# First layer of a two-layer attention kernel: inverse softmax sums by logarithm and exponential on ScalarE with one Newton step on VectorE, and 21 value places for 20

### Which function is being tuned?

```python
normed = hidden_states * jax.lax.rsqrt(var + EPS) * norm_w
q = split_heads(normed @ wq)
k = split_heads(key_value_states @ wk)
v = split_heads(key_value_states @ wv)
scores = jnp.einsum('bhqd,bhkd->bhqk', q, k)
attn = jax.nn.softmax(scores.astype(jnp.float32), axis=-1).astype(scores.dtype)
ctx = jnp.einsum('bhqk,bhkd->bhqd', attn, v)
ctx = ctx.transpose(0, 2, 1, 3).reshape(b, q_len, N_HEADS * D_KV)
return hidden_states + ctx @ wo
```

### What does the change do?

The reciprocal of the sums on DVE goes. In its place ACT computes exp(-ln(sum)) in two passes over 128x256, in its order behind the third and fourth exponentials of pair `n-1` (at the very end of the layer: behind the last exponential), and DVE improves that inverse r by one Newton step, r(2 - sum r), in two operations. The ring of values has 21 places. To find room for it, the two masks of the second layer are loaded into a part of `SP` that isn't in use at that time.

```diff
-    mq, mk = sb("mq32", [P, 2 * P]), sb("mk32", [P, P])
+    mq, mk = room[:, 6144:6144 + 2 * P], room[:, 6144 + 2 * P:6144 + 3 * P]
...
-    VR = 20
+    VR = 21
...
-        rden = sb("rden", [P, LQ])
+        rden, near = sb("rden", [P, LQ]), sb("near", [P, LQ])
...
+            def near_inverse(n):
+
+                act.wait_ge(d_mm, n + 1)
+                after(act, o_ev, n)
+                nc.scalar.activation(rden[:], value_bank(n)[:, LQ:2 * LQ], ACT.Ln).then_inc(den_log, 1)
+                act.wait_ge(den_log, n + 1)
+                nc.scalar.activation(rden[:], rden[:], ACT.Exp, scale=-1.0).then_inc(den_r, 1)
...
                     exps(n - 1, 2)
                     exps(n - 1, 3)
+                if old and n < NP:
+                    near_inverse(n - 2)
...
                     exps(n - 1, 6)
+                if n >= NP:
+                    near_inverse(n - 2)
...
             def weigh(n):
 
-                dve.wait_ge(d_mm, n + 1)
-                nc.vector.reciprocal(rden[:], value_bank(n)[:, LQ:2 * LQ]).then_inc(den_r, 1)
+                den = value_bank(n)[:, LQ:2 * LQ]
                 dve.wait_ge(den_r, n + 1)
+                nc.vector.scalar_tensor_tensor(near[:], den, -1.0, rden[:], ALU.mult, ALU.mult).then_inc(den_near, 1)
+                dve.wait_ge(den_near, n + 1)
+                nc.vector.scalar_tensor_tensor(rden[:], near[:], 2.0, rden[:], ALU.add, ALU.mult).then_inc(den_inv, 1)
+                dve.wait_ge(den_inv, n + 1)
                 after(dve, y_mm, n)
                 nc.vector.tensor_tensor(OA[:], value_bank(n)[:, 0:LQ], rden[:], ALU.mult).then_inc(o_ev, 1)
```

More of the change, by code:

```diff
@@ L336, in layer0_attention @@
         pv, o_ev = sem("pv0"), sem("o_ev")
-        d_mm, den_r = sem("d_mm"), sem("den_r")
+        d_mm, den_log, den_r, den_near, den_inv = sem("d_mm"), sem("den_log"), sem("den_r"), sem("den_near"), sem("den_inv")
         y_mm, y_add = sem("y_mm"), sem("y_add")
```

### Where does the old version spend its time?

One profiled execution on the slowest core, in us unless ns is written; L12 is line 12 of the kernel. 1 busy time (PEld: TensorE's weight loads), 2 busy tenths in 40 slices (PEclk: granted clock), 3 DMA queues, 4 the chain that ended last, 5 costly groups with the idle time before them and its releaser, 6 DMA issues. The chain is left out here.

```text
span 2428.1 us, 42038 instructions
## 1 busy us (share of the span) xinstructions
PE 2321.3 (96%) x15776; PEld 1441.9 (59%) x15776; DVE 1947.7 (80%) x3225; ACT 1742.3 (72%) x2681; POOL 1222.4 (50%) x631
## 2 busy tenths in 40 slices
PE   7999999999999999999999968999999999999997
PEld 5766766767766766667667644544444444444444
DVE  6888888898889888888898885666778877887862
ACT  6777777777777777777777744656777777777774
POOL 2687597696696696696786773321211012011000
PEclk9999999999999999999999987999999999999999
DMA  3000000000000000000000001001000000000001
GB/s 90 14 1 29 14 1 29 15 29 1 15 29 1 15 29 1 15 29 1 1 29 1 1 33 47 1 1 34 25 30 29 1 29 29 1 29 1 1 1 28
DMA packets 26918, 43.24 MB, mean 18 GB/s; under 512 B 3032, under 2 KB 24032, under 8 KB 24672
## 3 DMA queue, kind: packets, MB, share of 16 engines
q1 hardware_dynamic: 26720, 40.56, 4.9%
HBM read 25.87 MB, written 14.68 MB: 17 GB/s over the span
## 5 line engine op out<-in xcount | busy, mean ns | idle before, releaser
L1787 DVE TENSOR_REDUCE la_mxc<-la_ring 128x1 f32<-128x402 f32 x1024 | 536.1, 570 | 139.4 <-PE la_ring L1421 127.2
L725 ACT ACTIVATE SP<-SP 128x1024 f32<-128x1024 f32 (+1 forms) x448 | 441.9, 1010 | 228.4 <-DVE SP L848 228.1
L1617 ACT ACTIVATE la_pT<-la_st 128x1024 f32<-128x1024 f32 (+1 forms) x448 | 454.1, 1025 | 144.1 <-PE la_st L1451 110.7
L718 ACT COPY SP<-S 128x512 f32<-128x512 f32 (+1 forms) x832 | 469.3, 592 | 81.6 <-PE S L498 49.2
L836 DVE TENSOR_TENSOR mxk<-S,mxk 128x512 f32<-128x512 f32 (+1 forms) x704 | 484.3, 688 | 53.8 <-ACT SP L718 6.7
L848 DVE TENSOR_TENSOR SP<-SP,pM 128x1024 f32<-128x1024 f32 (+1 forms) x448 | 499.3, 1134 | 0.7 <-PE pM L560 0.7
L543 PE MATMUL pO<-SP,V 128*64 128x256 f32 x3276 | 397.0, 386 | 15.4 <-DVE OA L856 15.4
L414 POOL TENSOR_TENSOR acc<-SP 128x2048 f32<-128x2048 f32 x63 | 290.0, 4604 | 233.1 <-ACT SP L725 231.9
L496 PE MATMUL S<-qh,cTh 128*128 128x512 f32 (+1 forms) x832 | 344.8, 414 | 1.3 <-DVE mxk L836 1.3
L418 POOL TENSOR_TENSOR acc<-SP,acc 128x2048 f32<-128x2048 f32 x63 | 288.2, 4574 | 107.7 <-ACT SP L725 106.4
L498 PE MATMUL S<-qh,cTl 128*128 128x512 f32 (+1 forms) x832 | 327.8, 394 | 0.0
(11 more groups left out here) (236 smaller groups left out, 3187.5 us busy)
## 6 DMA issues: line engine op xcount, KB each, us to landing
kv_scratch<-kv SPq DMA_DIRECT2D x8, 1664.0 KB, 5.4
la_kvb<-kv_scratch SPq DMA_DIRECT2D x8, 1664.0 KB, 7.0
ctx_tok<-in_ctx SPq DMA_DIRECT2D x8, 768.0 KB
out<-xs SPq DMA_DIRECT2D x4, 256.0 KB, 2.3
xs<-in_x SPq DMA_DIRECT2D x1, 896.0 KB, 9.1
SP<-in_L_xattn_wq SPq DMA_DIRECT2D x1, 512.0 KB, 3.8
SP<-in_L_xattn_wk SPq DMA_DIRECT2D x1, 512.0 KB, 4.6
V<-in_L_xattn_wv SPq DMA_DIRECT2D x1, 512.0 KB, 6.4
```

Source lines behind the costliest of these rows:

```text
L718: nc.scalar.copy(SP[0:w, n % NB, tile_slot(t), :], ring[(KT * n + t) % RING][0:w, :]).then_inc(s_ev, 1)
L725: nc.scalar.activation(tiles, tiles, ACT.Exp).then_inc(ex, 1)
L1617: nc.scalar.activation(pT[0:w, i % 3, :], st[i % 2][0:w, :], ACT.Exp).then_inc(ex, 1)
L1787: nc.vector.reduce_max(mxc[:, c % 2, qt, j, k:k + 1], bank(("M", c, m))[:, 0:CH], AX.X).then_inc(r_dve, 1)
```

### What were the times without the change?

| | |
|---|---|
| Time, median of 3 | 2435.09 us |
| The profiled execution's own time, and its span | 2429.99 us, 2428.1 us |
| PE busy in the span | 2321.3 us (96%) |
| DVE busy | 1947.7 us (80%) |
| ACT busy | 1742.3 us (72%) |
| POOL busy | 1222.4 us (50%) |
| Granted TensorE clock, mean | 0.989 of full speed |

### Faster or slower?

Change in run time: +9.1%.

The kernel after the change took 2661.2 us (median of 4 runs, 2638.82 to 2666.69) against 2434.81 us before: 226.4 us more, a ratio of 1.0913 with a 95% interval of 1.0874 to 1.0951. The prediction said 2415 us. The profiled execution took 2666.69 us.

The account below looks back on a forecast made before the run. TensorE, busy 1263.05 of 1300 us, paces the first layer, leaving at most about 37 us to win. OA's wait (10 us) and the 21st value place (10 us) take 20 from 2435, giving 2415 us, between 2396 and 2432.

Parts of the forecast that it names:

- the price of the two VectorE operations: First layer, each pair of heads: two 128x256 operations cost about 0.85 us, replacing a 1748 ns reciprocal.
- the sum: Predicted total gain: 10 us from TensorE's wait for OA plus 10 us from the 21st value place, together 20 us.
- ScalarE's passes: Two 128x256 passes on ScalarE per pair, estimated at 0.4 us each, 0.85 us a pair with the hand-over.
- the pairs where ScalarE is the later engine: First-layer pairs in which VectorE was expected to wait for ScalarE's inverse, so that little is won.
- the other side that the forecast named: ScalarE passes of 0.6 us or more delay score copies; OA 0.3 us later in some 40 pairs, about 2447 us.
- The exchange of the reciprocal: First layer: replacing VectorE's reciprocal was to take 10 us off TensorE's 15.4 us wait for OA.
- The places alone: The 21st value place was to remove the V copy's 15 waits, 35.9 us in all, and gain 10 us.
- the wait of the transposes: Transposes of the maxima wait 0.66 us behind the delayed V copy; 15 such waits were to make the 10 us.
- the 10 that were counted on it: 10 us of TensorE's 15.4 us wait for OA, counted as won since the saving is not passed on everywhere.
- 57 forecast: VectorE was to save 0.9 us in each of 64 pairs, 57 us in all.

### Why was the prediction wrong?

The forecast was 2415 us with a 0.82 chance of faster; the kernel took 2661.2 us.

**The main cause.** The second operation of the Newton step, `rden = (near + 2) * rden`, takes both tensors from SBUF, and such a VectorE operation stands still while a GpSimd instruction that reads SBUF runs. GpSimd's 4.6 us addition of exponentials begins about a microsecond before it in 60 of the 64 pairs. The operation took 3633 ns on the mean in place of 424 ns, 232.5 us over 64 pairs. With that one intermediate put in PSUM, and the same instructions in the same order, the kernel took 2405.03 us; with GpSimd's 4.6 us additions cut into pieces of 1.3 us, and both tensors still in SBUF, it took 2428.54 us; and one unused multiply with two SBUF tensors in the kernel before cost 220.1 us by itself.

**The step that failed** is the price of the two VectorE operations, set at 0.85 us "by the multiply of 425 ns beside it". That multiply reads one tensor from PSUM, as does the reciprocal that was removed. The first new operation does too and took 423 ns. The second does not. The profile before showed how long GpSimd's additions are (4604 and 4574 ns), and the reciprocal ran beside them unharmed, so the danger lay in the new operand's place and not in any busy share. That trace even held one such case, at the end of the layer, where VectorE takes over half of an addition (its lines L864 and L869):

```profile
1437.19 2.38 POOL L432 TENSOR_TENSOR acc<-SP 128x1024 f32<-128x1024 f32 x1
1438.15 2.49 DVE L864 TENSOR_TENSOR acc<-SP 128x1024 f32<-128x1024 f32 x1
1443.34 1.21 DVE L869 TENSOR_TENSOR acc<-SP,acc 128x1024 f32<-128x1024 f32 x1
```

Both VectorE additions take two tensors from SBUF. The first, begun during a GpSimd addition, took 2.49 us; the second, with GpSimd idle, took 1.21 us for the same shape. The rule on two SBUF inputs in the Trainium skill, "SBUF — State Buffer", section "Who interferes with whom", would have raised it, and the runs agree: with one tensor from SBUF the operation took at most 427 ns beside GpSimd, with two it ended 0.27 to 0.30 us after GpSimd's instruction in each of 62 pairs.

**Why the loss was as large as it was.** `OA` gates the values of the next pair into the bank `pO`, so the wait went straight to TensorE, which paces this layer: its wait for `OA` rose from 15.4 to 185.2 us. A second part was not in the sum at all. TensorE's busy time rose by 2406.6 - 2321.3 = 85.3 us for the same 15776 matmuls. From 100 to 1500 us the granted clock was 0.93 of full speed on the mean; from 100 to 1400 us of the kernel before it was 1.00. The windows of the kernel after, around one such wait (the figure behind the five engines is the granted clock), show why:

```profile
560.00:563.00 3.00, 2.99 (x13) 2.08 (x12) 2.14 (x3) 2.97 (x7) 2.29 (x1) 1.00 0.00 0
563.00:566.00 3.00, 0.00 (x0) 0.00 (x0) 2.97 (x3) 0.77 (x2) 2.27 (x1) 1.00 0.01 3
566.00:569.00 3.00, 2.84 (x16) 1.78 (x16) 3.00 (x5) 1.16 (x2) 0.00 (x0) 0.63 0.00 0
569.00:572.00 3.00, 3.00 (x17) 2.11 (x15) 2.30 (x4) 2.28 (x4) 1.96 (x1) 0.80 0.00 0
572.00:585.00 13.00, 13.00 (x81) 9.44 (x81) 9.99 (x14) 8.78 (x15) 12.53 (x8) 1.00 0.01 1
```

TensorE does nothing from 563 to 566 us. In the next three microseconds the granted clock is 0.63 (partly the lower level, 1.2 GHz), then 0.80, and then again 1.00, the 2.4 GHz level. The 16 value matmuls right behind the wait took 3.14 us, the same 16 at full clock 1.95 us. Idle time of TensorE rose by (2664.9 - 2406.6) - 106.8 = 151.5 us, and with the 85.3 us of slower work this is the whole 236.8 us between the two profiled spans. The division of the loss into these two parts is read from the two traces; no run changed the clock alone. That the clock came back with the wait is measured: in the run with GpSimd's additions cut in four, TensorE waited 21.5 us for `OA` and was busy 2319.4 us.

**The other terms.** ScalarE's passes took 410 and 418 ns, for 0.4 us estimated. VectorE does wait for them in 51 of the 64 pairs (23.2 us in all), as foreseen for the pairs where ScalarE is the later engine, and the other side that the forecast named, passes of 0.6 us each and 2447 us, did not come about. The exchange of the reciprocal was worth having once no operation had two SBUF tensors: the kernel with PSUM intermediate and 21 places was 2432.53 - 2405.03 = 27.5 us faster than before, where the sum said 20. That the two lie so near is in part luck, as both terms were off. The places alone (2426.01 us) were worth 6.5 us, for 10 forecast; they removed the 35.9 us of waits of the `V` copy, but not the wait of the transposes, from which the 10 us had been worked out: 20.0 us before, 21.0 us with the places. The exchange was worth the other 21.0 us (2426.01 - 2405.03), for 10 forecast. TensorE's wait for `OA` went from 11.2 to 2.5 us, 8.7 us less, near the 10 that were counted on it; its other idle time fell by 6.2 us and its busy time by 5.1 us, which no term of the sum held. VectorE's busy time went from 1947.1 to 1894.3 us, 52.8 us less, for 57 forecast.

### What carries over to other kernels?

Before adding a VectorE operation, count how many of the tensors it reads lie in SBUF, and look at what GpSimd is doing at that moment. With two, its time is not that of its shape but up to the length of the GpSimd instruction it meets; one of the two in PSUM makes it free of that, and where this isn't possible, GpSimd's work in short instructions limits the wait (here a mean of 0.84 us for 3.63). The price of a new operation is to be taken from a row with the same operands in the same memories, not only with the same shape. And on an engine that paces a layer, a wait of some microseconds costs more than its length if the clock falls behind it.

### What did the runs show of the hardware?

- A held-up VectorE operation ends 0.27 to 0.30 us after the GpSimd instruction, less than the 0.42 us that it takes by itself. The addition of 128x1024 in the kernel before ended 1.08 us after GpSimd's, and the one alone took 1.21 us. In both about 0.13 to 0.14 us of the operation's own time falls before the recorded end of the GpSimd instruction.
- The wait is for the single GpSimd instruction: between two that follow each other at once VectorE comes in. Cutting the 128x2048 additions in four made GpSimd slower by 1285.0 - 1219.8 = 65.2 us in all, GpSimd being busy 53% of the span. What that alone cost the kernel no run shows: it took 23.5 us more than with the intermediate in PSUM, with 21.5 us of TensorE's waits for `OA` in place of 2.5 us.
- GpSimd is held up as well: the 54 pieces of these additions that began while the second Newton operation ran took 1.46 us on the mean (1.33 to 1.50), the other 450 took 1.28 us (1.26 to 1.32).
- Beside a GpSimd memset, which reads nothing, two VectorE multiplies of 128x2 with two tensors from SBUF were not held up: at 1454 us of the kernel before they took 0.16 us each, and ended while a memset still ran; without one they took 0.15 to 0.16 us.
- After 3.16 us in which TensorE waited, the granted clock in the next 3 us was 0.63. The stretch from 400 to 425 us, in which the Newton operation took only 0.8 us, kept a clock of 1.00, while other stretches of that length had 0.86 to 0.98.
